# A chain of four graph layers: scan products on VectorE with their sums on ScalarE, and the norm's weight and bias applied in the copy of the transposed layer

## The chip, the cores and the metric

The kernel runs on one core of one Trainium2 chip. The metric is the device time of one execution in microseconds (us), the median of three runs.

## What is computed

Four graph blocks run one after another over the same 3125 nodes and 50000 edges, sorted by destination, all in float32. The change touches two of them, L0 (hyperbolic sums along each node's edges, in order) and L3 (four attention layers with one head):

```python
def mobius_add(x, y):                       # row by row; x2, y2, xy are row sums of squares and products
    num = (1.0 + 2.0 * xy + y2) * x + (1.0 - x2) * y
    den = 1.0 + 2.0 * xy + x2 * y2
    return num / jnp.maximum(den, EPS)

messages = mobius_add(x[src], -x[dst])      # L0: 50000 edges, 3125 nodes, 128 columns
total, _ = jax.lax.scan(body, out0, (messages, dst))      # body: out[dst] = mobius_add(out[dst], message)

for l in range(N_LAYERS):                   # L3: four layers, one head
    Q = h @ WQ[l] + bQ[l]
    K = h @ WK[l] + bK[l]
    V = h @ WV[l] + bV[l]
    ...
    out = messages @ WO[l] + bO[l]          # messages: softmax-weighted sum of V over the edges of a node
    h = _layernorm(h + out, ln_g[l], ln_b[l])
return h @ Wout + bout
```

## The kernel before

Nodes are sorted by degree and cut into 25 tiles of 128 (T = 25, D = 128 columns, GROUP = 5 tiles to a group). An edge's rank is its place among the edges of its node, and four ranks make one item of a tile.

**The scan of L0** (lines 1028 to 1299) takes 26 steps, two to a turn of its loop, each step one group of five tiles and four ranks. Buffers alternate by parity j. In a step,
- SyncE loads the five slot records (`load_slots`, L1038), which give the rows to gather, once `scan_slots_free` says that the messages of two steps ago no longer read that buffer (or the copy h_copy). Behind them it stores five rank lists (`store_ranks`, L1047). Each DMA has a register load ahead of it.
- GpSimd gathers by 20 indirect DMAs (L1078), five to a rank,, into `ring0`. Each rank waits for `scan_free`, that is, until the same rank of two steps ago has been used.
- VectorE does two things. `Messages.next` computes the messages of the step ahead in 14 parts: part 0 holds 20 dot products of a source row and the destination row (L1156, result c), parts 1 to 12 are small operations of 20 values, part 13 signals `scan_slots_free` (L1195). `totals` adds the messages of the present step to the running sums, rank by rank, since each sum needs the one before: a multiplication and a reduction over 640 columns (L1224, L1231), a chain of small operations that ends in the factors (L1234 to L1264, the last signals `factor_ready`), then the scaled sum (L1266 to L1277). In ranks 1 to 3, `between()` puts one part of the messages into each of five gaps of that chain.
- ScalarE scales three of the five tiles of each rank (L1108) after `factor_ready` and signals `rows_scaled`, for which VectorE waits at L1274. It also copies the destination rows (L1092) and the rank lists (L1098).

**The finish of L3** (`finish_vector`, `finish_tensor`, `finish_scalar`, `finish_pool`, lines 2155 to 2389) comes at the end of each of the four layers. It works on 7 packs, six of four tiles and one of one tile, in slots: in one slot pack `behind` gets its keys, queries and rows for the next layer, pack `here` its output projection and layer norm, pack `ahead` its transposed means. The four engines hand on to each other:
- TensorE: `project_out` (L2251), `turn_means` (L2242), `turn_layer` (transposes, L2260), `keys` (L2267), `queries` (L2273), `products` (L2280, in three banks of PSUM).
- VectorE: `normalise` (L2191 adds the projection, L2194 and L2197 mean and variance, L2200 and L2201 after ScalarE's square root, L2206 two of the four tiles, L2211 times the norm's weight, L2212 plus its bias), then `keep_rows` (L2218) of the pack behind.
- ScalarE: `keep_means` (L2311), `scale` (L2303), `keep_layer` (L2328, a plain copy), `root` (L2315), `normalise` (L2321, the other two tiles), and the copies of keys and queries (L2332, L2338).
- GpSimd: adds the next layer's output bias to the residual (L2373) behind each transposition, and clears the sums once (L2369).

The last of the four layers has no pack behind.

## Time and profile before

| what | us |
|---|---|
| median of the runs | 4894.7 (4887.84 to 4898.49) |
| the profiled execution's own time | 4909.14 |
| its span | 4907.3 |
| VectorE busy | 3364.5 (69%) |
| GpSimd busy | 2804.3 (57%) |
| TensorE busy | 2007.1 (41%) |
| ScalarE busy | 1351.9 (28%) |

The span is the time from the first to the last record of one execution. Busy shares are means over many stages with different limits, so a stage has to be read by its own rows: what an engine does, for how long, and what ended its idle time.

### The profile page before, as it was taken

The page shows a single profiled execution, that of the slowest core. Times are in us where ns is not written, and L with a number is a line of the kernel's source. Part 1 is how long each engine was busy: PE and PEld are TensorE (multiplying, and loading weights), DVE is VectorE, ACT ScalarE, POOL GpSimd, SP SyncE. Part 2 cuts the span into 40 slices and gives each one's busy share as a digit, 9 for nine tenths or more (in the row PEclk, how much of TensorE's full clock was granted, in tenths as well). Part 3 has the DMA queues.
Part 4 walks back from the last instruction along what each step waited for, and adds up shares of the span by engine and source line. Part 5 has one row for each costly group of instructions (what it writes and reads, how often), then busy time and mean ns, then how long its engine had stood idle before and what let it go on. Part 6 is the DMA issues. An engine that isn't in the chain of part 4 may idle for free. (4 is left out here: it accounts for less than half of the span.)

```text
span 4907.3 us, 71446 instructions
## 1 busy us (share of the span) xinstructions
PE 2007.1 (41%) x10811; PEld 1637.8 (33%) x10811; DVE 3364.5 (69%) x12428; ACT 1351.9 (28%) x3531; POOL 2804.3 (57%) x2891
## 2 busy tenths in 40 slices
PE   1000000000024445244444434443488798787884
PEld 1000000000024444223333223333367476576674
DVE  6651888898878888766666666666566565666664
ACT  0210111111113333211111001111156465465563
POOL 1465656566237777147777067776067376474673
PEclk9999999999965555565555655555699899898996
DMA  1011333333124444133333133333066365464562
GB/s 39 21 9 30 47 45 45 44 45 45 19 49 94 94 94 94 41 86 104 105 104 105 35 91 105 105 104 88 33 185 179 94 188 150 121 188 109 164 182 46
DMA packets 458116, 432.56 MB, mean 88 GB/s; under 512 B 285203, under 2 KB 362796, under 8 KB 457427
## 3 DMA queue, kind: packets, MB, share of 16 engines
q0 software_dynamic: 117728, 289.15, 24.6%
q1 hardware_dynamic: 340214, 141.76, 11.9%
q14 instruction: 146, 1.20, 0.1%
q8 instruction: 28, 0.46, 0.0%
HBM read 377.66 MB, written 52.93 MB: 88 GB/s over the span
## 5 line engine op out<-in xcount | busy, mean ns | idle before, releaser
L1660 POOL DMA_INDIRECT rows<-table,sources x1344 | 1299.9, 967 | 843.6 <-issue 396.7
L1708 PE MATMUL ps<-pv,ident 128*128 128x136 f32 (+1 forms) x2688 | 716.0, 446 | 1038.4 <-DVE pv L1809 1037.5
L1708 PEld LDWEIGHTS ps<-pv,ident 128*128 128x128 f32 x2688 | 611.3, 326 | 1138.9 <-DVE pv L1809 1138.9
L2536 POOL DMA_INDIRECT rows<-table,sources x768 | 738.3, 961 | 429.0 <-issue 252.7
L1078 POOL DMA_INDIRECT stage<-table,slot x520 | 503.9, 969 | 325.7 <-DMA slot<-slots 158.6
L899 PE MATMUL ps<-ident,htile 128*128 128x128 f32 x150 | 29.2, 340 | 1322.3 <-ACT htile L874 1316.2
L899 PEld LDWEIGHTS ps<-ident,htile 128*128 128x128 f32 x150 | 22.2, 177 | 1329.7 <-ACT htile L874 1317.7
L1673 ACT ACTIVATE pv<-dif 128x16 f32<-128x16 f32 x336 | 77.9, 232 | 1393.8 <-DVE dif L1797 1393.4
L1775 DVE TENSOR_TENSOR prod<-rows,stage 128x512 f32<-128x512 f32 x224 | 155.1, 692 | 364.1 <-issue 250.0
L2554 PE MATMUL ps<-stage,query_now 128*128 128x400 f32 x768 | 306.6, 526 | 98.0 <-ACT query_now L2648 98.0
L2437 DVE TENSOR_TENSOR prod<-rows,stage 128x512 f32<-128x512 f32 x192 | 133.0, 693 | 176.9 <-issue 148.9
L1809 DVE TENSOR_TENSOR pv<-rows,pv 128x512 f32<-128x512 f32 x336 | 230.8, 687 | 28.6 <-ACT alpha L1674 20.4
L2657 ACT ACTIVATE pv<-rows,pv 128x128 f32<-128x128 f32 x768 | 245.4, 390 | 6.2
L1108 ACT ACTIVATE tb<-stage,r_ba 128x128 f32<-128x128 f32 x312 | 102.5, 391 | 513.8 <-DVE r_ba L1264 513.8
L2588 PE MATMUL ps<-pv,ident 128*128 128x129 f32 x1536 | 213.6, 284 | 23.9 <-ACT pv L2657 19.0
L2588 PEld LDWEIGHTS ps<-pv,ident 128*128 128x128 f32 x1536 | 194.9, 199 | 27.5 <-DVE acc L2425 17.3
L2554 PEld LDWEIGHTS ps<-stage,query_now 128*128 128x128 f32 x768 | 136.6, 197 | 178.2 <-DVE peak_of L2408 77.6
L1156 DVE CUSTOM_DVE_ANT_0 ta<-stage,h_copy 128x128 f32<-128x128 f32 x520 | 112.9, 286 | 92.8 <-DMA stage<-table,slot 86.5
L2425 DVE SCALAR_TENSOR_TENSOR acc<-acc,alpha,ps 128x129 f32 x192 | 66.8, 348 | 151.2 <-issue 83.3
L2579 PEld LDWEIGHTS ps<-stage,h_copy 128*128 128x128 f32 x1248 | 155.7, 195 | 42.3 <-ACT h_copy L2633 22.5
L2579 PEld LDWEIGHTS ps<-stage,htile 128*128 128x128 f32 x1152 | 141.9, 197 | 74.1 <-ACT htile L2633 66.5
L2579 PE MATMUL ps<-stage,htile 128*128 128x128 f32 x1152 | 156.4, 287 | 24.4 <-ACT htile L2633 23.6
(505 smaller groups left out, 5695.1 us busy)
## 6 DMA issues: line engine op xcount, KB each, us to landing
x_all<-edge_bias SPq DMA_DIRECT2D x192, 400.0 KB
rows<-table,sources POOLq DMA_INDIRECT x2112, 2.8
edge_bias<-stage SPq DMA_DIRECT2D x28, 800.0 KB
table<-stage SPq DMA_DIRECT2D x150, 128.0 KB
sources<-source_ranks SPq DMA_DIRECT2D x528, 2.0 KB
stage<-table,slot POOLq DMA_INDIRECT x520
slot<-slots SPq DMA_DIRECT2D x336, 4.0 KB, 1.7
slot<-slots SPq DMA_DIRECT2D x192, 2.0 KB
```

What stands on the lines that cost most here:

```text
L1078: G.indirect_dma_start(out=ring0[:, j, r, k, :], out_offset=None, in_=tables[0], in_offset=bass.IndirectOffsetOnAxis(ap=slot0[:, j, k, r:r ...
L1156: dot = V.tensor_tensor_reduce(tmp[:, r, k], src_h[:, r, k], h_copy[:, j, k * D:(k + 1) * D], 1.0, 0.0, ALU.mult, ALU.add, c[:, r, k:k + 1])
L1660: G.indirect_dma_start(out=rows[:, j, r, 0:table.shape[1]], out_offset=None, in_=table, in_offset=bass.IndirectOffsetOnAxis(ap=sources[:, ...
L1708: mm = nc.tensor.matmul(ps[:, j % 2, 0:W], ident[:, :], pv[:, j, r, 0:W], start=(r == 0), stop=(r == RANKS - 1))
L1775: m_prod = did.did(V.tensor_tensor(prod[:, :, :], row[:, :, 0:D], spread(query, 1, RANKS), ALU.mult))
L1809: V.tensor_tensor(out4[:, :, :, 0:Ch], row[:, :, value0:value0 + D].rearrange("p r (h c) -> p r h c", h=heads), spread(out4[:, :, :, Ch], ...
L2437: did.did(V.tensor_tensor(prod[:, :, :], rows[:, k, :, 0:D], spread(stage[:, bass.ds(t * W3 + 2 * D, D)], 1, RANKS), ALU.mult))
L2536: G.indirect_dma_start(out=rows[:, j, r, 0:table.shape[1]], out_offset=None, in_=table, in_offset=bass.IndirectOffsetOnAxis(ap=sources[:, ...
L2554: mm = nc.tensor.matmul(ps[:, SCORE_BANK + 2 * (c % 2) + b, 0:HALF_CHUNK], query_now[:, parity, :], keys_T[:, at:at + HALF_CHUNK], start=T ...
L2579: mm = nc.tensor.matmul(ps[:, MIX_BANK, 0:D], flip[g % 4][:, b * P:(b + 1) * P], stage[:, t * W3 + D:t * W3 + 2 * D], start=(t == 0), stop ...
L2588: mm = nc.tensor.matmul(ps[:, SUM_BANK, 0:W], ident[:, :], pv[:, j, r, 0:W], start=(r == 0), stop=(r == RANKS - 1))
L2657: ins = A.activation(pv[:, j, r, 0:D], rows[:, j, r, D:2 * D], ACT.Identity, scale=pv[:, j, r, D:D + 1])
```

## The change

In the scan, the 20 dot products of a step become four multiplications of 640 columns on VectorE (new parts 0 to 3, one to a rank) and 20 summing activations on ScalarE (`sum_products`), whose result VectorE awaits ahead of part 1. A table `PART_AT` says which gap takes which part: products in ranks 0 and 1, the small parts in ranks 2 and 3. `scan_slots_free` is signalled in part 7. ScalarE's order is written out in `turn`. In the finish of the first three L3 layers VectorE stops after the plain normalisation; the weight and bias are applied by ScalarE's copy of the transposed layer, where they are one value per partition, and by GpSimd in the residual, which gets one more multiplication per pack. Two more parameter columns are loaded, explicit waits for the parameters are added, and the slot orders of TensorE and ScalarE change in all four layers. `out_stored` is merged into `scattered`, and the last layer's vector work stays as it was.

```diff
-b_col = sb("b_col", [P, 2])
+b_col = sb("b_col", [P, 4])
...
-    for k, n in ((1, "ln_g"), (2, "ln_b"))]
+    for k, n in ((1, "ln_g"), (2, "ln_b"))] + [
+    (b_col[:, c:c + 1], a[f"L3_gnn_{n}"][l].rearrange("(p o) -> p o", o=1)) for c, n in ((2, "ln_g"), (3, "ln_b"))]
...
-MESSAGE_PARTS = 14
+MESSAGE_PARTS = 16
+products_ready = sem("products_ready")
+SCALAR_STEP = 2 * RANKS
+SCALED_AT, SUMMED_AT = (2, 5, 7, 8), 6
+PART_AT = {(0, 1): 1, (0, 2): 1, (0, 4): 1, (1, 0): 1, (2, 4): 2, (3, 4): 2}
+PART_AT.update({(r, place): 1 for r in (2, 3) for place in range(4)})
...
-    def scale_rows(step, pair, j):
-
-        for r in range(RANKS):
-            act.wait_ge(factor_ready, step * RANKS + (r + 1))
-            if r == 0:
-                copy_ranks(step, pair, j)
-            for k in range(SCAN_VECTOR_TILES, GROUP):
-                ins = A.activation(w_rows[:, k, :], ring0[:, j, r, k, 0:D], ACT.Identity, scale=r_ba[:, k:k + 1])
-            ins.then_inc(rows_scaled, 1)
+    def scale_rows(step, r, pair, j):
+
+        act.wait_ge(factor_ready, step * RANKS + (r + 1))
+        if r == 0:
+            copy_ranks(step, pair, j)
+        for k in range(SCAN_VECTOR_TILES, GROUP):
+            ins = A.activation(w_rows[:, k, :], ring0[:, j, r, k, 0:D], ACT.Identity, scale=r_ba[:, k:k + 1])
+        ins.then_inc(rows_scaled, 1)
+
+    def sum_products(step, r):
+
+        act.wait_ge(products_ready, step * RANKS + (r + 1))
+        tmp = flat(ta[:, :, :])[:, r * GROUP * D:(r + 1) * GROUP * D]
+        for k in range(GROUP):
+            ins = A.activation(tmp[:, k * D:(k + 1) * D], tmp[:, k * D:(k + 1) * D], ACT.Identity,
+                               accum_out=e_c[:, r, k:k + 1])
+        ins.then_inc(rows_scaled, 1)
+
+    def turn(step, pair, j, last=False):
+        if not last:
+            sum_products(step + 1, 0)
+        scale_rows(step, 0, pair, j)
+        if not last:
+            sum_products(step + 1, 1)
+            sum_products(step + 1, 2)
+        scale_rows(step, 1, pair, j)
+        if not last:
+            sum_products(step + 1, 3)
+        scale_rows(step, 2, pair, j)
+        scale_rows(step, 3, pair, j)
...
-            scale_rows(q * 2 + j, q, j)
+            turn(q * 2 + j, q, j)
...
             part, self.part = self.part, self.part + 1
             if part == 0:
-
                 dve.wait_ge(h_copied, self.pair * 2 + (j + 1))
-                for r in range(RANKS):
-                    dve.wait_ge(scan_gathered[j][r], self.pair * (16 * GROUP) + 16 * GROUP)
+            if part < RANKS:
+                dve.wait_ge(scan_gathered[j][part], self.pair * (16 * GROUP) + 16 * GROUP)
+                V.sem_inc(vector_go, 1)
+                V.tensor_tensor(tmp[:, part], src_h[:, part], h_copy[:, j, :].rearrange("p (k d) -> p k d", k=GROUP),
+                                ALU.mult).then_inc(products_ready, 1)
+                return
+            part -= RANKS - 1
+            if part == 1:
+                if isinstance(self.pair, int) and self.pair * 2 + j == 0:
+                    dve.wait_ge(rows_scaled, RANKS)
+                else:
+                    dve.wait_ge(rows_scaled, self.pair * (2 * SCALAR_STEP)
+                                + ((j - 1) * SCALAR_STEP + RANKS + SUMMED_AT))
             else:
                 did.need(dve, self.mark)
-            if part == 0:
+            if part == 1:
                 V.sem_inc(vector_go, 1)
-                for r in range(RANKS):
-                    for k in range(GROUP):
-                        dot = V.tensor_tensor_reduce(tmp[:, r, k], src_h[:, r, k], h_copy[:, j, k * D:(k + 1) * D],
-                                                     1.0, 0.0, ALU.mult, ALU.add, c[:, r, k:k + 1])
-                did.did(dot)
-            elif part == 1:
                 did.did(V.tensor_scalar(a, c, -2.0, 1.0, ALU.mult, ALU.add))
...
                 did.did(V.tensor_tensor(t2, alpha_, x2, ALU.mult))
+                V.memset(step_mark[:, 0:1], 0.0).then_inc(scan_slots_free, 1)
...
-            elif part == 13:
-
-                V.memset(e_t3[:, 0, 0:1], 0.0).then_inc(scan_slots_free, 1)
...
-        def between():
-            if ahead is not None and ahead.part < MESSAGE_PARTS:
-                ahead.next(did)
-
+        def between(r, place):
+            if ahead is not None:
+                for _ in range(PART_AT.get((r, place), 0)):
+                    ahead.next(did)
...
-            if r > 0:
-                between()
+            between(r, 0)
...
-            dve.wait_ge(rows_scaled, step * RANKS + (r + 1))
+            dve.wait_ge(rows_scaled, step * SCALAR_STEP + (RANKS + (r + 1 if ahead is None else SCALED_AT[r])))
...
+        if not last:
+            ready.append(mark)
+            return
...
+        dve.wait_ge(params_in.sem, params_here)
...
+        scalar_did.need(pe, scaled_at[g])
...
+        if slot_no == 1:
+            pe.wait_ge(params_in.sem, params_here)
+        if not last and behind >= 0:
+            turn_layer(behind)
         if 0 <= here < NPACK:
             project_out(here)
         if ahead < NPACK:
             turn_means(ahead)
         if not last and behind >= 0:
-            turn_layer(behind)
             keys(behind)
...
-        A.copy(h_T(g), ps[:, H_BANK, 0:cols_of(g)]).then_inc(group_turned, 1)
+        A.activation(h_T(g), ps[:, H_BANK, 0:cols_of(g)], ACT.Identity, bias=b_col[:, 3:4], scale=b_col[:, 2:3]
+                     ).then_inc(group_turned, 1)
...
+        if not last and behind >= 0:
+            keep_layer(behind)
+        if ahead + 1 < NPACK:
+            scale(ahead + 1)
         if ahead < NPACK:
             keep_means(ahead)
-        if ahead + 1 < NPACK:
-            scale(ahead + 1)
-        if not last and behind >= 0:
-            keep_layer(behind)
         if 0 <= here < NPACK:
             root(here)
...
+    pool.wait_ge(params_in.sem, params_here)
+    pool_did.did(G.tensor_tensor(v_out[:, 0:D], v_out[:, 0:D], v_out[:, 2 * D:3 * D], ALU.add))
...
+        pool_did.did(G.tensor_tensor(part, part, spread(v_out[:, D:2 * D], 1, len(pack)), ALU.mult))
+        pool_did.need(pool, pool_did.n)
         pool_did.did(G.tensor_tensor(part, part, spread(v_out[:, 0:D], 1, len(pack)), ALU.add))
```

On VectorE, rank 0 of a step in the scan; before, its gaps were empty:

```order
L1244 TENSOR_TENSOR edge_v<-r_xy,r_ts 128x5
L1248 SCALAR_TENSOR_TENSOR r_den<-edge_v,r_om 128x5 [waits scan_did]
L1249 SCALAR_TENSOR_TENSOR r_nr<-edge_v,edge_m 128x5
L1252 TENSOR_SCALAR r_den<-r_den 128x5 [waits scan_did]
L1256 RECIPROCAL r_den<-r_den 128x5 [waits scan_did]
L1260 TENSOR_TENSOR r_ab<-r_nr,r_den 128x10 [waits scan_did]
L1264 TENSOR_TENSOR r_ba<-r_ab,edge_al 128x5 [waits scan_did]
```

With the change, the same stretch (ta is the buffer of the products):

```order
L1273 TENSOR_TENSOR edge_v<-r_xy,r_ts 128x5
L1178 TENSOR_TENSOR ta<-stage,h_copy 128x640 [waits h_copied,scan_gathered1_0]
L1276 SCALAR_TENSOR_TENSOR r_den<-edge_v,r_om 128x5 [waits scan_did]
L1277 SCALAR_TENSOR_TENSOR r_nr<-edge_v,edge_m 128x5
L1280 TENSOR_SCALAR r_den<-r_den 128x5 [waits scan_did]
L1178 TENSOR_TENSOR ta<-stage,h_copy 128x640 [waits scan_gathered1_1]
L1283 RECIPROCAL r_den<-r_den 128x5 [waits scan_did]
L1286 TENSOR_TENSOR r_ab<-r_nr,r_den 128x10 [waits scan_did]
L1178 TENSOR_TENSOR ta<-stage,h_copy 128x640 [waits scan_gathered1_2]
L1289 TENSOR_TENSOR r_ba<-r_ab,edge_al 128x5 [waits scan_did]
```

Three products stand in rank 0, each waiting for its own rank's gathers; the fourth stands in rank 1.

On ScalarE, one step of the scan with the change, from the copy of h on; before, it held the rows of L1097, L1103 and L1112 alone:

```order
L1097 COPY h_copy<-h_all 128x640
L1120 ACTIVATE ta,edge_c<-ta 128x128 [waits products_ready]
L1120 ACTIVATE ta,edge_c<-ta 128x128 x4
L1103 COPY rank_out<-stage 128x20 [waits ranks_stored1,factor_ready]
L1112 ACTIVATE tb<-stage,r_ba 128x128 x3
L1120 ACTIVATE ta,edge_c<-ta 128x128 [waits products_ready]
L1120 ACTIVATE ta,edge_c<-ta 128x128 x4
L1120 ACTIVATE ta,edge_c<-ta 128x128 [waits products_ready]
L1120 ACTIVATE ta,edge_c<-ta 128x128 x4
L1112 ACTIVATE tb<-stage,r_ba 128x128 [waits factor_ready]
L1112 ACTIVATE tb<-stage,r_ba 128x128 x2
```

The sums of the step ahead now stand between the scalings of the present one.

On TensorE, one slot of the finish with the change; before, the rows of w_out and htile stood ahead of the transposes of h_all:

```order
L2292 MATMUL ps<-ident,h_all 128x128 [waits scalar_did,finish_did]
L2292 MATMUL ps<-ident,h_all 128x128 x3
L2282 MATMUL ps<-w_out,h_copy 128x128 [waits finish_did,turned]
L2282 MATMUL ps<-w_out,h_copy 128x128 x3
L2273 MATMUL ps<-ident,htile 128x128 [waits turned,staged_tile]
L2273 MATMUL ps<-ident,htile 128x128 x3
L2299 MATMUL ps<-hT,w_in 128x512 [waits group_turned]
```

The projection of the pack `here` has moved behind the transposition of the pack `behind`, which now also waits for ScalarE's half of the normalisation.

## Rows read from the trace of the kernel before

**Rows 1.** The page: its first line.

```profile
span 4907.3 us, 71446 instructions
```

**Rows 2.** Windows: stretch, length, busy time per engine, TensorE's granted clock, DMA share, GB/s.

```profile
560.00:817.40 257.40, 0.00 (x0) 0.00 (x0) 223.28 (x1307) 37.94 (x112) 156.81 (x164) 1.00 0.36 45
...
3838.00:3897.00 59.00, 43.71 (x160) 27.59 (x159) 40.73 (x123) 26.04 (x60) 11.04 (x9) 0.80 0.16 54
...
4825.90:4861.00 35.10, 15.50 (x63) 12.95 (x62) 27.09 (x98) 16.59 (x43) 0.00 (x0) 0.50 0.00 0
```

**Rows 3.** Timeline of VectorE, one scan step: start, duration, idle before.

```profile
818.05 0.06 DVE L1195 MEMSET edge_t<- 128x1 f32 x1
...
829.46 0.29 DVE L1156 CUSTOM_DVE_ANT_0 ta<-stage,h_copy 128x128 f32<-128x128 f32 x1 [0.27 <-issue]
...
833.79 0.16 DVE L1243 TENSOR_TENSOR state<-r_xy,r_ts 128x5 f32 x1
...
847.16 0.06 DVE L1195 MEMSET edge_t<- 128x1 f32 x1
...
849.99 0.17 DVE L1282 TENSOR_TENSOR state<-r_t 128x5 f32 x1
```

**Rows 4.** The same timeline, the next step, up to its end.

```profile
855.46 0.17 DVE L1221 TENSOR_TENSOR r_t<-state,edge_ac 128x10 f32<-128x10 f32 x1 [5.31 <-issue]
...
858.12 0.38 DVE L1252 TENSOR_SCALAR r_den<-r_den 128x5 f32<-128x5 f32 x1
858.53 0.19 DVE L1256 RECIPROCAL r_den<-r_den 128x5 f32<-128x5 f32 x1
...
861.47 0.82 DVE L1224 TENSOR_TENSOR tb<-stage 128x640 f32<-128x640 f32 x1
862.21 0.15 DVE L1227 TENSOR_TENSOR state<-r_t 128x5 f32 x1
...
884.18 0.16 DVE L1282 TENSOR_TENSOR state<-r_t 128x5 f32 x1
```

**Rows 5.** Timelines of GpSimd and of SyncE's queue around the same steps.

```profile
825.79 0.96 POOL L1078 DMA_INDIRECT stage<-table,slot  x1 [0.30 <-issue]
834.89 0.95 POOL L1078 DMA_INDIRECT stage<-table,slot  x1 [8.15 <-DMA slot<-slots]
...
800.77 12.73 SPq L1047 DMA_DIRECT2D source_ranks<-rank_out  x5
820.74 11.19 SPq L1038 DMA_DIRECT2D slot<-slots  x5
```

**Rows 6.** Timeline of ScalarE: sums of squares behind the scan; groups of its scan work.

```profile
1326.29 0.29 ACT L1319 ACTIVATE tb<-stage 128x128 f32<-128x128 f32 x1
...
1326.58 0.29 ACT L1319 ACTIVATE tb<-stage 128x128 f32<-128x128 f32 x1
...
L1108 ACT ACTIVATE tb<-stage,r_ba 128x128 f32<-128x128 f32 x312 | 102.5, 391 | 513.8 <-DVE r_ba L1264 513.8
```

**Rows 7.** Timeline of the finish of the first L3 layer, one slot.

```profile
3854.05 0.69 DVE L2191 TENSOR_TENSOR h_all<-h_all,ps 128x512 f32<-128x512 f32 x1 [0.47 <-PE ps L2251]
3856.77 1.13 PE L2267 MATMUL ps<-hT,w_in 128*128 128x512 f32 x2 [1.88 <-ACT hT L2328]
3858.34 0.69 DVE L2211 TENSOR_TENSOR h_all<-h_all,v_out 128x512 f32<-128x512 f32 x1 [0.38 <-ACT h_all L2321]
3859.68 1.63 DVE L2218 TENSOR_TENSOR stage<-ps,b_in 128x256 f32<-128x256 f32 x4
3861.78 0.69 DVE L2191 TENSOR_TENSOR h_all<-h_all,ps 128x512 f32<-128x512 f32 x1 [0.47 <-PE ps L2251]
```

**Rows 8.** The same timeline: GpSimd and VectorE in a later slot.

```profile
3878.97 1.27 POOL L2373 TENSOR_TENSOR h_all<-h_all,v_out 128x512 f32<-128x512 f32 x1 [5.95 <-PE ps L2260]
3880.17 2.93 POOL L2369 MEMSET acc<- 128x3400 f32 x1
3881.16 2.21 DVE L2206 TENSOR_SCALAR h_all<-h_all,sm 128x128 f32<-128x128 f32 x2
```

More of the change, by code:

```diff
@@ L231, in program @@
         x_gathered = Count(sem("x_gathered"))
-        out_stored = Count(sem("out_stored"))
         stored = Count(sem("stored"))
@@ L948, in _ @@
                             pool.wait_ge(group_added, added + t // GROUP + 1)
-                            out_stored.did(G.indirect_dma_start(
+                            scattered.did(G.indirect_dma_start(
                                 out=out, out_offset=bass.IndirectOffsetOnAxis(ap=node_id[0:rows_here, t:t + 1], axis=0),
                                 in_=x_all[0:rows_here, t, :], in_offset=None), 16)
-                        out_stored.need(pool, out_stored.n)
+                        scattered.need(pool, scattered.n)
                 elif table is not None:
@@ L1099, in copy_ranks @@
                            ).then_inc(ranks_copied, 1)
-                def scale_rows(step, pair, j):
-                    for r in range(RANKS):
-                        act.wait_ge(factor_ready, step * RANKS + (r + 1))
-                        if r == 0:
-                            copy_ranks(step, pair, j)
-                        for k in range(SCAN_VECTOR_TILES, GROUP):
-                            ins = A.activation(w_rows[:, k, :], ring0[:, j, r, k, 0:D], ACT.Identity, scale=r_ba[:, k:k + 1])
-                        ins.then_inc(rows_scaled, 1)
+                def scale_rows(step, r, pair, j):
[24 more added lines that the diff above has]
+                    scale_rows(step, 3, pair, j)
                 copy_h(0, 0)
                 copy_h(1, 1)
+                for r in range(RANKS):
+                    sum_products(0, r)
                 with act.Fori(0, n) as q:
@@ L1115, in _ @@
                         copy_h(q * 2 + (j + 2), j)
-                        scale_rows(q * 2 + j, q, j)
+                        turn(q * 2 + j, q, j)
                 for j in range(2):
-                    scale_rows(n * 2 + j, n, j)
+                    turn(n * 2 + j, n, j, last=(j == 1))
             @block.vector
@@ L1244, in totals @@
                         m = did.did(V.tensor_tensor(v[:, 2], xy, ts, ALU.add))
-                        if r > 0:
-                            between()
+                        between(r, 1)
                         did.need(dve, m)
@@ L1252, in totals @@
                         m = did.did(V.tensor_scalar(den, den, EPS_BALL, None, ALU.max))
-                        if r > 0:
-                            between()
+                        between(r, 2)
                         did.need(dve, m)
                         m = did.did(V.reciprocal(den, den))
-                        if r > 0:
-                            between()
+                        between(r, 3)
                         did.need(dve, m)
                         m = did.did(V.tensor_tensor(r_ab[:, :, :], r_nr[:, :, :], spread(den, 1, 2), ALU.mult))
-                        if r > 0:
-                            between()
+                        between(r, 4)
                         did.need(dve, m)
@@ L2170, in attend @@
             last = next_table is None
+            params_here = params_in.n + 16 * len(loads)
             cols_of = lambda g: len(PACKS[g]) * D
@@ L2232, in all_packs @@
                     did.need(dve, ready[-1])
+                    scalar_did.need(dve, scaled_at[-1])
                     V.sem_inc(vector_go, 1)
@@ L2342, in finish_scalar @@
                 if not last:
+                    act.wait_ge(params_in.sem, params_here)
                     scalar_did.did(A.activation(b_col[:, 1:2], b_col[:, 1:2], ACT.Copy, scale=float(D) ** -0.5))
```

## The prediction

> **What bounds the kernel now.** The page gives the span, 4907.3 us [rows 1]; the change touches two stages, so I read those alone: the windows for what is busy in each, then the timelines. All distances below are from start to start, since neighbouring records overlap.
>
> In the scan VectorE is busy for 223.3 of 257.4 us and nothing else comes near it [rows 2]. Its timeline shows why. A step starts its 20 dot products at 829.46 and its next small operation at 833.79 [rows 3]: 4.3 us, with 0.3 us of idle time ahead. From the end of that step (849.99) to the end of the next (884.18) pass 34.2 us, of which 5.3 are idle time at the loop's turn, ended by "issue" [rows 3, 4]: the registers of the new pair are loaded there, once per two steps. So a step without the stall takes 28.9 us, and a pair 2 x 28.9 + 5.3 = 63.1.
>
> A second loop is nearly as long. From the signal that frees the slot buffer (818.05) GpSimd needs until 834.89 to begin a step's gathers, 16.8 us, and it waited 8.15 us for the slots [rows 3, 5]. The 20 gathers start 0.95 + 0.30 us apart, 25.1 in all. The last gather of a step starts at 825.79 and the dots at 829.46, 3.7 later; from the dots to the next such signal (847.16) it is 17.7 [rows 3, 5]. Counted on from the start of the last gather, 16.8 + 19 x 1.25 + 3.7 + 17.7 = 62.0 for two steps. SyncE is the third: five slot loads 11.2 us and five rank stores 12.7, each lot with one more register load of some 2.7 us ahead (11.19 less the last issue, over four intervals), 29.3 per step, 58.6 per pair [rows 5]. Three engines thus stand within 5 us of each other, and taking time off VectorE alone would gain little.
>
> In the finish of L3 TensorE is busy 43.7 and VectorE 40.7 of 59.0 us [rows 2], so neither sets the pace alone: they hand on to each other. A slot takes 7.7 us (additions at 3854.05 and 3861.78). In it, TensorE's keys wait 1.88 us for the copy of the transposed layer, which stands behind two other jobs on ScalarE, and VectorE waits 0.38 us for ScalarE's tiles ahead of the two operations with weight and bias [rows 7].
>
> **The scan, part by part.** Removed: the dots, 4.3 + 0.3 = 4.6 us a step. Added: four products of 128x640. The nearest row is the multiplication of the same shape, at 861.47 with the next operation at 862.21, 0.74 us each [rows 4], 3.0 in all. Their waits: the dots' lead-in of 0.3 served six instructions; each product has one or two waits, so I take 0.15 each, 0.6, with bounds 0 and 0.3 each. Against that, three products fill gaps of rank 0 in which VectorE waited for its own results: the reciprocal starts 0.41 behind the operation ahead of it where independent ones start 0.07 to 0.10 apart [rows 4]; I estimate 0.6 over three gaps (bounds 0 and 0.7). The small parts move from rank 1 to ranks 2 and 3, where some stand back to back and depend on each other: estimated at 0.3 more (bounds 0 and 0.5). Net 4.6 - 3.0 - 0.6 + 0.6 - 0.3 = 1.3 us off a step, 26 steps, **34 us**. The bounds are 4.6 - 3.0 - 1.2 - 0.5, about 0, and 4.6 - 3.0 + 0.7 = 2.3, or 60 us. The stall of 5.3 us stays.
>
> The other loops move too. The last product needs the last gather only in rank 1, and the slot signal comes in rank 3's first gap, two ranks later, about 2 x 6.5 us + 0.7 where 17.7 stood: 62.0 becomes about 58. SyncE stays at 58.6. VectorE's pair becomes 63.1 - 2.6 = 60.5, so it remains the bound, by 2 us.
>
> ScalarE takes over 20 sums. The nearest row is the sum of squares of a 128x128 tile with its read-out, one every 0.29 us [rows 6]: 5.8 us a step, beside 12 scalings of 0.39 [rows 6] and two copies, in all under 12 of 30 us. What counts is the order. The sums of rank 0 (1.5 us) lie between product 0 and the factors of rank 0, which come two products later, about 2.6 us. The ten sums of ranks 1 and 2 (2.9 us) lie between the scaling of rank 0 and the factors of rank 1, about 5 us. Those of rank 3 are done about 2 us before VectorE asks. I cost ScalarE's part at nothing; what it costs if the cover is too short is rival B. In front of the first step the dots stand uncovered; there 4.3 us become a product and five sums, 2.2: **2 us** (0 to 6, since early steps wait for gathers). Scan: 36 us.
>
> **The finish, part by part.** VectorE loses a wait of 0.38 and two operations of 0.69: from 3858.34 to the rows at 3859.68 it is 1.34, together 1.7 us a slot. ScalarE's copy with weight and bias runs beside. With `keep_layer` first on ScalarE the wait of 1.88 goes as well [rows 7]. Late next is TensorE: 43.7 us over 7 packs are 6.2 a slot, and the projection now stands behind the transposes. I expect slots of 6.6 where they took 8.1 on average (the 57 us from the first addition on, by seven), except the first, where TensorE begins at the low clock and is the bound anyway, and the small last one: five slots at 1.5 us, **7.4 us** a layer, 22 over three layers. The last layer gains about 1.2 us, since its first square root no longer stands behind a scaling. Bounds per layer: 2, if the transposes ahead of the projection take back most, and 12, which is all of 1.7 us a slot; so 6 to 37 for the finish. GpSimd's extra multiplications (1.27 us each [rows 8]) end long before the next pack: nothing. Two more column loads and the waits for parameters, which were issued some 200 us earlier, cost nothing; if they delay SyncE it is about 1 us a layer.
>
> GpSimd's memset runs from 3880.17 to 3883.10, and VectorE's two scaled tiles, begun at 3881.16, take 2.21 instead of the 0.6 that two records of 0.35 make; they end with it [rows 8]. That overlap stays as it is. The Trainium skill (SBUF - State Buffer, section "Who interferes with whom") says that a VectorE instruction in a two-port mode, or with two SBUF inputs against a GpSimd one that reads SBUF, blocks until the other has finished. It speaks against this change, as GpSimd now reads and writes SBUF twice as long per pack; this row agrees with its first half. By it, rival C would be the likeliest; by the rows, GpSimd begins with the copy of the transposed layer and is done 2.6 us later, before the scaled tiles start about 4 us into the slot.
>
> **Sum.** 36 + 23 = 59 us. The profiled execution's own 4909.1 becomes 4850. It lies 14.4 above the median of the runs; from the median, 4894.7 - 59 = **4836 us**.
>
> **Rivals.**
> A. The slot loop or SyncE becomes the scan's bound: loads stand behind stores, so the signal's being earlier helps one parity only. For it: the margin of 2 us per pair, and 8.15 us of waits for slots today. Against it: VectorE hardly waits for gathers in these rows. Then the scan gains 0.5 a step, 13 + 2, with the finish's 23: 38, **4857 us**.
> B. Slower: ScalarE is late in the scan. It decides in rank 1: above 0.5 us per sum (5 us for ten) VectorE waits at the memset ahead of the running sum, and above 0.52 in rank 0 too. The delay is 10x - 5 + 5x - 2.6 for x us per sum; it eats the whole gain of 59 us (2.3 a step) from x = 0.66. At 0.8 it is 4.4 a step, 114 us: **4950 us**. For it: an activation record of 0.39 [rows 6] plus a read-out not overlapped. Against it: the row of 0.29.
> C. The finish gains nothing, because GpSimd's doubled work holds up VectorE by some 1.1 us a pack, 21 packs: 36 alone, **4859 us**. For it: rows 8; against it: the timing above.
> D. TensorE stays at its low level (the last layer's stage has a granted clock of 0.50 of full speed, 1.2 GHz, the others 0.80 [rows 2]) and, now in the chain, makes slots of 12 us: 21 x 4 = 84 slower there, 4943 us. For it: only the last layer; against it: TensorE gets less idle time here, not more.
>
> **How the numbers follow.** Forecast 0.58, A 0.21, C 0.12, B 0.05, D 0.04. The range runs from 4806, near the bounds of both stages' gains, to 4878, past A and C; B and D and both tails stay out. A measurement of this kernel can tell 0.2%, 10 us: faster than 4885 are the forecast, A and C but for their worst ends, 0.88; within 0.2% 0.06, slower 0.06.
>
> **What would show it.** In the changed profile: product records of 0.82 us, sums every 0.29; no idle time above 0.2 us at the memset that follows the factors (else B); idle time at the products ended by gathers (A); a pair of 60.5 us; GpSimd's wait for slots shorter; the scan's 26 steps 34 us shorter. In the finish: no wait of keys for hT above 0.5, slots of 6.6 us, and scaled tiles of 0.6 us per pair except once a layer (else C). A finish that gains under 2 us a layer, or a scan step above 29 us, makes the prediction wrong.

## The result, and the profile after

| what | before | after |
|---|---|---|
| median of the runs, us | 4895.8 (4887.84 to 4898.49) | 4839.1 (4835.66 to 4842.35) |
| ratio, with its 95% interval | 1 | 0.9881 (0.987 to 0.9893) |
| the profiled execution's own time | 4909.14 | 4835.66 |
| its span | 4907.3 | 4833.8 |

The change takes 1.19% off, 57 us; 59 were forecast. The two spans differ by 73.5 us. The profile of before lay above its median and the one of after below, and where the program is the same, the trace of after is some 6 us shorter. So the traces say where the time went, and the medians how much it is.

The windows of the changed kernel (columns as in [rows 2]): its scan over the same stretch, 59 us of the finish of the first L3 layer, and two slots of it from the middle of the layer (the steady slots below).

```profile
560.00:817.40 257.40, 0.00 (x0) 0.00 (x0) 228.41 (x1061) 92.94 (x472) 169.91 (x170) 1.00 0.38 47
3805.40:3864.40 59.00, 42.26 (x172) 27.41 (x171) 34.28 (x114) 27.91 (x59) 23.96 (x21) 0.84 0.21 70
3818.61:3830.30 11.69, 10.96 (x58) 7.84 (x57) 8.61 (x35) 9.46 (x23) 5.11 (x5) 1.00 0.27 90
```

Two slots of the kernel before, from the addition of [rows 7] on:

```profile
3854.05:3870.83 16.78, 12.92 (x58) 8.81 (x57) 11.66 (x39) 9.23 (x22) 2.53 (x2) 0.90 0.21 68
```

In the scan VectorE is still the busiest and ScalarE has gone from 38 to 93 us. In the finish two slots take 11.7 us in place of 16.8. The same 58 matmuls take 10.96 us in place of 12.92, because the granted clock is 1.00 of full speed (2.4 GHz) throughout where it was 0.90 on average; and TensorE is now idle for 0.4 us per slot.

**The scan.** Timeline of VectorE in the changed kernel, rank 0 of a step (L1307 ends the step before, L1289 is the last factor, L1299 the memset that waits for ScalarE, L1251 begins rank 1):

```profile
804.08 0.16 DVE L1307 TENSOR_TENSOR state<-r_t 128x5 f32 x1
...
806.86 0.83 DVE L1178 TENSOR_TENSOR ta<-stage,h_copy 128x640 f32<-128x640 f32 x1
...
807.92 0.83 DVE L1178 TENSOR_TENSOR ta<-stage,h_copy 128x640 f32<-128x640 f32 x1
...
809.00 0.83 DVE L1178 TENSOR_TENSOR ta<-stage,h_copy 128x640 f32<-128x640 f32 x1
809.76 0.15 DVE L1289 TENSOR_TENSOR r_ba<-r_ab,edge_al 128x5 f32<-128x5 f32 x1
...
811.21 0.06 DVE L1299 MEMSET r_hu<- 128x1 f32 x1
...
812.19 0.16 DVE L1251 TENSOR_TENSOR r_t<-state,edge_ac 128x10 f32<-128x10 f32 x1
...
831.73 0.16 DVE L1307 TENSOR_TENSOR state<-r_t 128x5 f32 x1
864.30 0.16 DVE L1307 TENSOR_TENSOR state<-r_t 128x5 f32 x1
```

The three products stand in their gaps, 1.1 us apart with the small work between them. The memset has no bracket: VectorE did not wait for ScalarE. A step without the stall is 27.65 us (831.73 - 804.08) where it was 28.9, and one with it is 32.57. Over ten steps without a wait for gathers (710.78 to 1013.63) a pair is 60.6 us; the corresponding ten of before (722.35 to 1040.63, with one such wait of 0.7 us) make 63.7.

ScalarE in the same rank:

```profile
807.72 0.31 ACT L1120 ACTIVATE ta<-ta 128x128 f32<-128x128 f32 x1 [4.11 <-DVE ta L1178]
...
808.03 0.29 ACT L1120 ACTIVATE ta<-ta 128x128 f32<-128x128 f32 x1
...
810.03 0.23 ACT L1103 COPY rank_out<-stage 128x20 int32<-128x20 int32 x1 [0.74 <-DVE r_ba L1289]
```

A sum every 0.29 to 0.31 us; before the scaling it was ScalarE that waited, 0.74 us.

SyncE's queue over one pair, slot loads and rank stores in turn (start, length of the lot; the last lot is cut off by the end of the window):

```profile
802.38 11.16 SPq L1043 DMA_DIRECT2D slot<-slots  x5
816.20 11.48 SPq L1052 DMA_DIRECT2D source_ranks<-rank_out  x5
830.18 11.45 SPq L1043 DMA_DIRECT2D slot<-slots  x5
845.21 14.01 SPq L1052 DMA_DIRECT2D source_ranks<-rank_out  x5
862.69 5.77 SPq L1043 DMA_DIRECT2D slot<-slots  x3
```

Between the lots lie 2.5 to 3.6 us, about the one register load that each needs. From 802.38 to 862.69 are 60.3 us. What SyncE waited for between 560 and 1240 us, first in the kernel before, then in the changed one (in total, times, longest):

```profile
SPq L1035 <- DVE edge_t L1195: 37.3, 13, 6.0
...
SPq L1040 <- DVE step_mark L1212: 8.7, 5, 2.7
SPq L1048 <- ACT rank_out L1103: 3.0, 3, 1.5
```

That is 3.5 us of waits per pair before and 1.1 now, so SyncE's own work is some 60 us per pair in both: it has hardly any idle time left and stands level with VectorE. GpSimd's waits for slots fell over the same stretch from 130.7 to 81.9 us, as forecast. The scan, from its first gather to the sums of squares behind it, is 28.9 us shorter. Of the 24 steps between the end of the first and of the 25th, each takes 30.57 us on average where it took 31.69, 1.1 less and not the 1.5 of the undisturbed stretch. Over half of the difference is in one late place where VectorE waited 5.6 us for gathers, another part in a second one with 3.4 us near 1245. The first, followed back: a lot of rank stores that took 16.75 us, then GpSimd waiting for the slots behind it, then VectorE:

```profile
1062.21 16.75 SPq L1052 DMA_DIRECT2D source_ranks<-rank_out  x5
...
1096.68 0.94 POOL L1083 DMA_INDIRECT stage<-table,slot  x1 [8.26 <-DMA slot<-slots]
...
1117.12 0.83 DVE L1178 TENSOR_TENSOR ta<-stage,h_copy 128x640 f32<-128x640 f32 x1 [3.89 <-DMA stage<-table,slot]
1124.09 0.82 DVE L1178 TENSOR_TENSOR ta<-stage,h_copy 128x640 f32<-128x640 f32 x1 [1.74 <-DMA stage<-table,slot]
```

**The finish.** One slot of the changed kernel, first L3 layer (L2217 adds the projection, L2292 transposes the layer, L2363 is the copy with weight and bias, L2299 the keys, L2312 the products, L2247 the rows, L2412 and L2414 GpSimd's two operations):

```profile
3818.61 0.69 DVE L2217 TENSOR_TENSOR h_all<-h_all,ps 128x512 f32<-128x512 f32 x1 [0.90 <-PE ps L2282]
...
3821.91 1.64 DVE L2247 TENSOR_TENSOR stage<-ps,b_in 128x256 f32<-128x256 f32 x4
...
3822.39 0.70 PE L2312 MATMUL ps<-w_in,hT 128*128 128x256 f32 x2 [0.36 <-DVE stage L2247]
...
3822.92 0.60 PE L2292 MATMUL ps<-ident,h_all 128*128 128x128 f32 x4
...
3823.56 0.78 ACT L2363 ACTIVATE hT<-ps,b_col 128x512 f32<-128x512 f32 x1
3823.60 1.28 POOL L2412 TENSOR_TENSOR h_all<-h_all,v_out 128x512 f32<-128x512 f32 x1 [3.22 <-PE ps L2292]
...
3824.69 1.02 PE L2299 MATMUL ps<-hT,w_in 128*128 128x512 f32 x2
3824.96 1.27 POOL L2414 TENSOR_TENSOR h_all<-h_all,v_out 128x512 f32<-128x512 f32 x1
```

The keys' wait of 1.88 us [rows 7] is gone: the copy runs beside the projection. The next addition is at 3824.45, so the slot takes 5.85 us. The only wait left in TensorE's loop is 0.36 us for the bank that VectorE empties at L2247. From the first addition to the next layer's first bias addition the three layers take 55.4, 57.3 and 56.8 us where they took 68.3, 68.6 and 68.5; in the last layer, from the first addition to the next stage's first copy, it is 2.2 us less.

### The profile page after: what moved, and what is told of

Same layout as the page of the kernel before. It is cut to its first block and busy times, and to the rows that moved or that the text cites. A ratio compares the mean times of both kernels' runs of the same rounds, so it can differ in the third digit from the quotient of the medians.

```text
span 4833.8 us, 71621 instructions
## 1 busy us (share of the span) xinstructions
PE 1973.8 (41%) x10811; PEld 1617.7 (33%) x10811; DVE 3310.4 (68%) x11450; ACT 1510.3 (31%) x4571; POOL 2841.6 (59%) x2915
## 3 DMA queue, kind: packets, MB, share of 16 engines
q14 instruction: 145, 1.19, 0.1%
## 5 line engine op out<-in xcount | busy, mean ns | idle before, releaser
L1083 POOL DMA_INDIRECT stage<-table,slot x520 | 521.7, 1003 | 281.3 <-issue 152.0
L2629 PE MATMUL ps<-pv,ident 128*128 128x129 f32 x1536 | 215.4, 286 | 24.5 <-ACT pv L2698 16.8
L1120 ACT ACTIVATE ta<-ta 128x128 f32<-128x128 f32 x520 | 152.4, 294 | 204.0 <-DVE ta L1178 204.0
L1112 ACT ACTIVATE tb<-stage,r_ba 128x128 f32<-128x128 f32 x312 | 102.5, 391 | 317.6 <-DVE r_ba L1289 317.6
```

Source lines behind the costliest of these rows:

```text
L1083: G.indirect_dma_start(out=ring0[:, j, r, k, :], out_offset=None, in_=tables[0], in_offset=bass.IndirectOffsetOnAxis(ap=slot0[:, j, k, r:r ...
L1120: ins = A.activation(tmp[:, k * D:(k + 1) * D], tmp[:, k * D:(k + 1) * D], ACT.Identity, accum_out=e_c[:, r, k:k + 1])
L2629: mm = nc.tensor.matmul(ps[:, SUM_BANK, 0:W], ident[:, :], pv[:, j, r, 0:W], start=(r == 0), stop=(r == RANKS - 1))
```

## The experiments

Twelve more runs were each timed beside the kernel before on the same chip. Ratios are to that kernel, with 95% intervals; 0.001 is 4.9 us. "Layer" is the distance from a layer's first addition to the next layer's first bias addition, in the trace, mean of three layers; before it is 68.5.

| kernel | ratio | interval | layer, us | scan ends |
|---|---|---|---|---|
| the change (first timing) | 0.9881 | 0.987 to 0.9893 | 56.5 | 1288.6 |
| the change, repeated | 0.9878 | 0.9863 to 0.9893 | 57.1 | 1289.6 |
| scan alone | 0.9933 | 0.992 to 0.9947 | 67.6 | 1279.9 |
| finish alone | 0.9934 | 0.992 to 0.9947 | 56.6 | |
| finish: weight and bias alone | 1.0005 | 0.9996 to 1.0014 | 66.6 | |
| finish: both orders alone | 0.999 | 0.9981 to 0.9999 | 66.2 | |
| finish: weight, bias, ScalarE's order | 0.9953 | 0.994 to 0.9967 | 57.5 | |
| finish: weight, bias, TensorE's order | 1.0016 | 1.0007 to 1.0026 | 68.1 | |
| the change, slot signal late | 0.9878 | 0.9863 to 0.9893 | | 1288.9 |
| the change, twice as many sums | 0.9912 | 0.9898 to 0.9925 | | 1300.7 |
| the change, products together | 0.9885 | 0.987 to 0.99 | | 1281.9 |
| the change, half products | 0.9854 | 0.9839 to 0.9869 | | 1272.6 |
| the change, more GpSimd work | 0.9942 | 0.9928 to 0.9955 | 67.2 | |

"Scan ends" is the end of VectorE's last step; before it is 1317.95.

**The two stages apart.** The kernel before with the scan's edits alone, and with those of the finish alone.

> The kernel before with the change of the scan alone (products on VectorE, sums on ScalarE, the slot signal in part 7); the finish of L3 as before. The two traces put 29 us of the gain into the scan. Theory (the two parts are independent): 27 to 33 us below the kernel before, a pair of scan steps of 60.4 to 61.2 us, finish slots as before (8.1 us on average). Rival (part of the gain of the finish comes from what the scan leaves behind, or the scan's gain is lost later): under 24 us.

> The kernel before with the change of the finish alone (weight and bias in the copy, both slot orders, waits for the parameters). Theory: additive, so the rest of the measured 57 us, 25 to 38 us below the kernel before, with slots of 5.9 us and 11 to 13 us per layer in the first three. My prediction's own term would be 23 us (7.4 a layer and 1.2).

Scan alone 0.9933, 33 us (26 to 39) off; finish alone 0.9934, 32 us (26 to 39). The two multiply to 0.9867, inside the interval of the repeated change (0.9863 to 0.9893) and just below that of the first timing, so the parts are independent within what can be told. The same code of the scan ends at 1279.9 here, at 1288.6 and 1289.6 in the two profiles of the whole change, and at 1285.2 in the run with more GpSimd work. Of the 9 us between the first two, 6 are in VectorE's waits for gathers (31 against 37 us without the first). One profile therefore doesn't settle a few us of the scan.

**Which part of the finish.** Weight and bias with the old orders, and the new orders with weight and bias left on VectorE:

```diff
 # both orders alone: TensorE
+if not last and behind >= 0:
+    turn_layer(behind)
 if 0 <= here < NPACK:
     project_out(here)
...
 # and ScalarE
-if ahead < NPACK:
-    keep_means(ahead)
+if not last and behind >= 0:
+    keep_layer(behind)
 if ahead + 1 < NPACK:
     scale(ahead + 1)
-if not last and behind >= 0:
-    keep_layer(behind)
+if ahead < NPACK:
+    keep_means(ahead)
```

> Finish only, weight and bias in the copy and on GpSimd, but TensorE and ScalarE keep the slot orders of before. Theory (hand-over chain: both parts of the edit take links out of one chain, each alone gives only its own): VectorE's 1.7 us per slot come off and the keys' wait for the copy stays or grows, 5 to 8 us per layer, 15 to 24 us in all. Rival (VectorE's time is all that matters): 11 us per layer and 30 us or more. Second rival (the orders are all that matters): under 6 us in all.

> The kernel before with the new slot orders of TensorE and ScalarE alone; VectorE still multiplies by the weight and adds the bias. Theory (hand-over chain): the projection then waits behind transposes that wait for VectorE's weight and bias, so 0 to 4 us per layer and 2 us in the last layer, 2 to 14 us in all. Rival (the orders give most of it): 8 us per layer, 26 us in all.

Weight and bias alone gain nothing that the timing shows (1.0005; the trace has 2 us a layer), the orders alone about 5 us (0.999), the two together 32. The theory gave the weights 15 to 24 us and was wrong there. Its second rival had the number, under 6, but not the reason, since by it the orders alone would have given 26. A slot of the run with weights alone:

```profile
3850.87 0.76 ACT L2337 ACTIVATE hT<-ps,b_col 128x512 f32<-128x512 f32 x1
...
3851.68 1.12 PE L2274 MATMUL ps<-hT,w_in 128*128 128x512 f32 x2 [2.08 <-ACT hT L2337]
...
3854.14 1.72 DVE L2222 TENSOR_TENSOR stage<-ps,b_in 128x256 f32<-128x256 f32 x4 [1.18 <-PE ps L2287]
```

The keys still wait, 2.08 us, for the copy on ScalarE; VectorE, which is done earlier, waits 1.18 us for the products of TensorE. The time taken off VectorE has become its idle time. And of the run with the orders alone:

```profile
3857.98 0.69 DVE L2212 TENSOR_TENSOR h_all<-h_all,v_out 128x512 f32<-128x512 f32 x1
3858.59 1.63 DVE L2218 TENSOR_TENSOR stage<-ps,b_in 128x256 f32<-128x256 f32 x4
3859.06 0.70 PE L2280 MATMUL ps<-w_in,hT 128*128 128x256 f32 x2 [2.16 <-DVE stage L2218]
...
3859.60 0.90 PE L2260 MATMUL ps<-ident,h_all 128*128 128x128 f32 x4
3860.29 1.91 PE L2251 MATMUL ps<-w_out,h_copy 128*128 128x128 f32 x8
```

The keys no longer wait, but the last two products wait 2.16 us for a bank that VectorE empties behind weight and bias, and after that idle time the transposes take 0.90 us and the projection 1.91, where they take 0.60 and 1.06 at the full clock. So two loops of nearly equal length lie over each other: TensorE, ScalarE's copy, TensorE; and TensorE, VectorE's rows, TensorE. Shortening one leaves the other.

Then the weights with only one engine's new order:

> The change of the finish alone (scan as before), but TensorE keeps its slot order of before; weight and bias in the copy and ScalarE's new order stay. In the run with weights alone TensorE's keys waited 2.08 us per slot for a copy that stood behind 0.59 and 1.27 us of other work on ScalarE; that copy now comes first. Theory (that queue on ScalarE is what held the gain of the weights back): slots of 6.1 to 6.5 us in place of 7.55, most of the gain, 22 to 30 us below the kernel before. Rival (TensorE's order is the one that matters): under 8 us.

> The change of the finish alone (scan as before), but ScalarE keeps its slot order of before; weight and bias in the copy and TensorE's new order stay. Theory: the copy of the transposed layer still stands behind the copy of the means, which now comes later than the transposes, and behind four scalings, so the keys wait 2 us or more, slots stay at 7.3 to 8 us, and 0 to 6 us are gained. Rival (TensorE's order matters most): slots under 6.5 us and 22 us or more.

Weights with ScalarE's order give 0.9953, 23 us, with slots of 6.55 us and the keys' wait down to 0.87. Weights with TensorE's order give 1.0016, 8 us slower than before, where 0 to 6 us faster was expected, with slots of 7.3 to 8 us: its steady slots take 9.7 us, in each the keys wait 2.51 us, and in one they then take 1.65 us in place of 1.02. Its layers come to 68.1 us all the same, as its last slots are shorter (7.12 and 7.03 us against 7.55 and 8.86), so the trace shows no gain but does not show where the 8 us lie; that stays open. The profile of the kernel before is of little help there, as that execution lay 12 to 17 us above the medians of its kernel. What holds the gain of the weights back is thus ScalarE's queue; TensorE's order is of no use without ScalarE's. With it, it is worth 1 us a layer by the traces (57.5 to 56.6) and 9 us in all by the ratios (0.9953 to 0.9934), whose intervals overlap; which is right is not settled.

**GpSimd in the finish.** Two further multiplications of every pack, by a tile of ones:

```diff
+for _ in range(2):
+    pool_did.did(G.tensor_tensor(part, part, spread(ones[:, 0:D], 1, len(pack)), ALU.mult))
+    pool_did.need(pool, pool_did.n)
 pool_did.did(G.tensor_tensor(part, part, spread(v_out[:, D:2 * D], 1, len(pack)), ALU.mult))
```

> The changed kernel with two more GpSimd multiplications (by one) of every pack in the finish of the first three layers: 5.1 us of GpSimd work per pack instead of 2.5, behind each transposition. GpSimd then still works while VectorE runs its scaled tiles and its reciprocal. Rival C's mechanism (GpSimd holds VectorE up): VectorE's small operations or scaled tiles stretch to the end of the GpSimd operation, 0.5 to 1.3 us per pack, 10 to 27 us slower than the changed kernel. If the two don't disturb each other except at a memset: within 5 us.

0.9942 beside 0.9878 of the repeated change on the same chip: 31 us by the ratios (26 by the medians, 4864.95 against 4838.96), where 10 to 27 were expected for rival C's mechanism. Its slots take 7.26 us:

```profile
3816.49 1.27 POOL L2418 TENSOR_TENSOR h_all<-h_all,v_out 128x512 f32<-128x512 f32 x1
...
3817.21 0.57 DVE L2228 SCALAR_TENSOR_TENSOR sm<-ln_mv,sm 128x4 f32<-128x4 f32 x1
3817.82 1.62 DVE L2233 TENSOR_SCALAR h_all<-h_all,sm 128x128 f32<-128x128 f32 x2
3817.84 1.26 POOL L2420 TENSOR_TENSOR h_all<-h_all,v_out 128x512 f32<-128x512 f32 x1
```

The operation on four columns that reads two tiles takes 0.57 us in place of 0.16 and ends with GpSimd's (3817.78 and 3817.76), and the scaled tiles take 1.62 in place of 0.60. This is what rival C said. The reciprocal on four columns just ahead, with one input, kept its 0.18 us beside the same GpSimd operation. None of it happens in the steady slots of the change because GpSimd's 2.6 us (3823.60 to 3826.23) end before VectorE's reciprocal. The rule of the Trainium skill that was weighed in the prediction (SBUF - State Buffer, section "Who interferes with whom") names the mechanism rightly. The addition of 512 columns and the statistics, which ran beside GpSimd in this trace, kept their 0.69 and 0.87 us. At the small last pack the change does meet the hold-up, once in each of three layers (1.06, 0.85 and 0.85 us, where 0.32 stood before):

```profile
3844.92 1.06 DVE L2227 SCALAR_TENSOR_TENSOR sm<-ln_mv,sm 128x1 f32<-128x1 f32 x1
```

**The scan's limits.** The signal for the slot buffer moved from part 7 to the end of part 12; 20 more activations on ScalarE; three products in one gap; products and sums of 64 columns:

```diff
 # twice as many sums
 for k in range(GROUP):
+    A.activation(ps[:, (r * GROUP + k) // 4, (k + r) % 4 * D:((k + r) % 4 + 1) * D], ident[:, :],
+                 ACT.Identity, accum_out=spare[:, r, k:k + 1])
     ins = A.activation(tmp[:, k * D:(k + 1) * D], ...
...
 # products together
-PART_AT = {(0, 1): 1, (0, 2): 1, (0, 4): 1, (1, 0): 1,
+PART_AT = {(0, 1): 3, (1, 0): 1,
...
 # half products
-V.tensor_tensor(tmp[:, part], src_h[:, part], h_copy[...]
+V.tensor_tensor(tmp[:, part, :, 0:D // 2], src_h[:, part, :, 0:D // 2], h_copy[...][:, :, 0:D // 2]
```

> The changed kernel with the signal that frees the slot buffer at the end of part 12 instead of part 7 (some 3 us later in the step). Theory (VectorE's pair of 60.5 us is the bound, the slot loop is about 58 us): the slot loop becomes about 61 us, so 0 to 1.5 us per pair are lost, 0 to 20 us against the changed kernel, with VectorE's waits for gathers growing from 37 us (without the first) to 40 to 60. Rival A (the slot loop already is the bound): all of 3 us per pair, 36 us or more slower than the changed kernel.

> The changed kernel with 20 more summing activations of the same shape per step on ScalarE, reading a constant tile and writing to spare places, one ahead of each real one: each sum takes 0.58 us instead of 0.29. By the prediction's formula for rival B (10x - 5 + 5x - 2.6, x = 0.58): 0.8 us in rank 1 and 0.3 in rank 0, 1.1 us per step, 29 us slower than the changed kernel, seen as idle time at the memset behind the factors. If ScalarE has more slack than I reckoned: no change. If the sums' read-out also stands in the way of the scalings: over 50 us.

> The changed kernel with the first three products back to back in one gap of rank 0 instead of in three gaps. By the prediction's term (0.6 us over three gaps filled), two gaps are no longer filled: 0.4 us per step, 10 us slower than the changed kernel. If gaps give nothing (the engine does not wait for its own results): no change. ScalarE's sums of rank 0 now start earlier against the factors, so no wait for ScalarE is expected.

> The changed kernel with products and sums over 64 of the 128 columns of each row, so half of each dot product is left out. VectorE has some 0.33 us less per product, 1.3 us per step, 2.6 per pair. Theory (VectorE is the bound by 2 us per pair, the slot loop and SyncE's queue come next): 1.3 to 2.4 us per pair gained, 17 to 31 us faster than the changed kernel, with more waits for gathers. Rival A (slot loop or SyncE already the bound): under 10 us. If VectorE has more room than I reckoned: all of 34 us.

*Signal late*: 0.9878, no different from the change, and the scan ends at the same place. The theory held at its lower end; VectorE's waits for gathers, without the first, stay at 37 us, below the 40 to 60 expected. SyncE's full queue would explain it, as the slot loads stand behind the rank stores anyway: its waits for the signal grew from 8.7 to 20.2 us between 560 and 1240 us, 1 us per pair for a signal some 3 us later. The end of the scan did not move.

*Twice the sums*: 0.9912, 16 us slower than the change by the ratios (2 to 27 by the ends of both intervals). The wait appeared where it was expected:

```profile
570.10 0.06 DVE L1301 MEMSET r_hu<- 128x1 f32 x1 [0.65 <-ACT tb L1113]
...
576.82 0.06 DVE L1301 MEMSET r_hu<- 128x1 f32 x1 [0.42 <-ACT tb L1113]
```

It is 1.0 us per step, 24.6 us in 48 waits, where 1.1 was worked out; but 0.65 of it lies in rank 0, where 0.3 had been reckoned, and 0.3 to 0.5 in rank 1 in place of 0.8. ScalarE starts its first sum 0.86 us after the product starts, which the formula had left out. Not all of it reaches the end, since gathers then are in time: VectorE's waits for them, without the first, fall from 37 to 26 us. So rival B's mechanism exists, and 0.29 us per sum keeps clear of it.

*Products together*: 0.9885, the same as the change. 10 us slower was expected. From the end of the step before to rank 1 its undisturbed steps take 8.27 us where the change's take 8.11, so two filled gaps are worth some 0.2 us a step and not 0.4, 4 us in all, which the time can't show.

*Half products*: 0.9854, 12 us faster than the change by the ratios (0 to 26 by the ends of both intervals). VectorE has 2.6 us less work per pair, but over ten pairs (617.98 to 1218.89) a pair takes 60.1 us where those of the change (621.85 to 1234.26) take 61.2: 1.1 us less, not 2.6. What stopped it is in SyncE's queue (the last lot again cut off):

```profile
989.08 13.66 SPq L1052 DMA_DIRECT2D source_ranks<-rank_out  x5
1006.09 11.30 SPq L1043 DMA_DIRECT2D slot<-slots  x5
1019.78 13.63 SPq L1052 DMA_DIRECT2D source_ranks<-rank_out  x5
1036.36 11.22 SPq L1043 DMA_DIRECT2D slot<-slots  x5
1050.21 8.74 SPq L1052 DMA_DIRECT2D source_ranks<-rank_out  x3
```

61.1 us per pair with only the register loads between the lots, and VectorE's waits for gathers, without the first, grow to 55 us. Expected were 17 to 31 us, or under 10 if another loop was the bound already; 12 lies between and the timing can't decide. The rows side with a second bound that has been reached.

**The change, repeated.**

> The changed kernel as it is, once more, for a second profile and for a time on the same chip as the runs beside it. Expected: a ratio of 0.988 to the kernel before, slots of 5.85 us in the finish, steps of 27.7 us without the stall in the scan, and a scan end that may differ by some us from that of the first profile, since the waits for gathers vary.

0.9878, with steady slots of 5.85 us as expected, and steps without the stall of 27.6 to 27.8 us, more where a gather was late (one of 32.3, with 4.5 us of waits, is in the same late place as in the first profile); the scan ends 1 us behind that of the first profile.

## Why the prediction was right

**The sum.** 59 us were forecast, 57 measured, 4836 against 4839.1. By stages it was 36 + 23; measured apart they are 33 and 32, each with an interval of 6 us to either side. So the scan was right within its interval, and the finish was short by about 9 us (its 23 lie outside 26 to 39). That the total came within 2 us of the forecast is in part luck: the finish's 9 too few are offset by the scan's 3 too many and by 8 us between the whole (57) and the sum of its parts (65), which lie within the intervals.

**The scan's terms.** The dots' 4.6 us went. For the rest the ranks of a step can be compared (median start to start of steps without the stall, us):

| | rank 0 | rank 1 | rank 2 | rank 3 |
|---|---|---|---|---|
| before | 6.02 | 10.29 | 6.13 | 6.35 |
| after | 7.80 | 6.25 | 6.75 | 6.66 |

Rank 0 grew by 1.8 us with three products, and the fourth takes 0.74 in rank 1: some 2.5 us where the sum had 3.0 (3.0 + 0.6 less 0.6 for filled gaps). Ranks 2 and 3, which took over the small parts, grew by 0.9 together; rank 1 lost 4.0, of which the exchange of dots for a product makes 3.9. The moved parts thus cost about 0.8 us and not 0.3, more than their bound of 0.5. Two terms were off by half a microsecond each in opposite directions, so that the net 1.3 held by luck as much as by reckoning. The step fell from 28.9 to 27.65 us where 27.6 was forecast, the pair from 63.7 to 60.6 where 63.1 and 60.5 stood, the stall stayed (5.3 before, 4.9 of difference between the two steps now), and the first step gained 1.8 us from the first gather to its end (72.8 to 71.0) where 2 were forecast. In the profile the average step gained 1.1 and not 1.3, and here **rival A** shows in part; other profiles of the same scan have 1.1, 1.3 and 1.5. "SyncE stays at 58.6" was the weak figure. It took the five rank stores from one lot of 12.7 us; over the scan of either kernel they take 11.3 to 16.8, and SyncE's own work is some 60 us per pair. VectorE's margin over SyncE is thus not 2 us but about none. Half products showed it: the next microsecond taken off VectorE is mostly lost. **Rival B** did not occur: no wait at the memset, and with doubled sums the wait came.

**The finish's terms.** 7.4 us a layer and 1.2 were forecast, 12.0 and 2.2 came in the trace, at the bound of 12 (12.9 in the first layer). The mechanism was right, slots without the keys' wait and without the two operations, with TensorE late next. The step that was mis-sized is "43.7 us over 7 packs are 6.2 a slot". Those 43.7 us were measured at a granted clock of 0.80 [rows 2]. In the steady slots of before the clock is 0.90 and the matmuls take 6.46 us a slot; in those of the change it is 1.00 and they take 5.48. TensorE could go at 5.85, not 6.6. The five middle slots therefore gave 9.6 us a layer on average, 1.9 each where 1.5 stood. Another 2.5 us came behind the last addition of a layer, for which the sum had no term. The sum also added the two parts' gains as if each were worth something alone; the runs show them worth 0 and 5 us alone and 32 together. **Rival C** did not occur in the steady slots, for the reason given, the timing: but with 0.6 us to spare (3826.23 against VectorE's reciprocal at 3826.83), and twice as much GpSimd work cost most of the finish's gain. At the last pack it did occur, 0.5 to 0.7 us a layer. Beside the memset the two scaled tiles take 2.12 us once a layer, as forecast. **Rival D** went the other way: TensorE's clock rose.

**Nothing.** The two column loads and the waits for parameters left no wait in the trace of the finish, as forecast. The merged semaphore was not tried by itself, and nothing in the trace speaks for it.

What stays open: why SyncE's rank stores take between 11.3 and 16.8 us for the same five stores (the difference lies in the register loads between the stores: between 560 and 1210 us they make 6.8 to 12.4 us of a lot, all the rest 4.4 to 4.6), and whether fewer of them would bring the scan to VectorE's own 58 us in the run with half products. Neither was tried.

## What to carry to other kernels

Where engines hand on to each other in a ring, look for every loop that closes in one turn and write down the length of each: an edit that shortens one of two equal loops measures as nothing, and can be worth all of it together with its partner (here 0 and 5 us alone, 32 together), so judge such edits as a pair and in each combination. A queue's order is part of the edit; here, with the weights moved, ScalarE's new order brought 23 us against the kernel before, and TensorE's alone left it 8 slower. And busy time that was measured at a lowered clock is no lower bound for a matmul stage (6.46 us a slot at 0.90 became 5.48 at 1.00): take its rows from a stretch at the full clock.

## What the runs showed of the hardware

- TensorE's granted clock was below 1.00 in the steady slots of the finish of three kernels whose slots held 1.9 to 2.5 us of idle time: in the two slots of before it averages 0.90 (1.88 us of waits in each), with TensorE's order alone beside the weights 0.82 (2.51 us of waits for the copy in each), with both orders alone 0.90 (2.16 and 1.63 us of waits for VectorE), and 1.00 in the change (0.36 us). The exception is the run with weights alone, which held 1.00 in its two slots with waits of 2.08 us. So the waits alone do not say what clock is granted. Two slots each of both orders, TensorE's order and weights alone:

```profile
3853.49:3869.89 16.40, 12.62 (x58) 9.48 (x57) 11.39 (x39) 9.21 (x22) 2.56 (x3) 0.90 0.22 71
3857.98:3877.35 19.37, 14.35 (x58) 9.68 (x57) 9.17 (x34) 9.62 (x22) 5.09 (x5) 0.82 0.17 56
3848.77:3863.88 15.11, 10.96 (x58) 8.14 (x57) 9.35 (x35) 9.30 (x22) 5.06 (x4) 1.00 0.22 70
```

- A GpSimd multiplication of 128x512 held up VectorE's operation on 4 columns with two inputs in SBUF (0.16 to 0.57 us) and the scaled tiles (0.60 to 1.62 us), while an addition with an operand in PSUM (0.69), the statistics (0.87) and a reciprocal of 4 columns (0.18) kept their times beside it. Beside GpSimd's memset the same two-input operation kept its 0.16 us (3839.07) and the scaled tiles did not (2.12).
- An activation that also sums 128 columns costs 0.29 us from one to the next, its separate read-out of 0.19 us included, also when 20 of them stand in a row.
- Filling a gap between dependent small operations on VectorE was worth about 0.1 us each (8.27 against 8.11 us for two gaps), so three products could be put together without a measurable loss.
- A register load in SyncE's queue took between 1.0 and 3.1 us for the same instruction, and with it a lot of five small stores 11.3 to 16.8 us.
